# VectorE makes the low part of each batch's expert matrix, and attention's loop is written out

**Profile.** The page is one execution under the profiler, slowest core; times in us unless marked ns, Lnnn a source line. Parts: engine busy times, 40 slices in busy tenths (PEclk is TensorE's granted clock), DMA queues, the critical chain, the costliest instruction groups (busy, mean ns, idle before and its releaser), DMA issues. The chain is left out here.

```text
span 1682.5 us, 26275 instructions
## 1 busy us (share of the span) xinstructions
PE 1468.4 (87%) x8130; PEld 1236.8 (74%) x8130; DVE 1205.9 (72%) x2783; ACT 946.5 (56%) x2290; POOL 616.4 (37%) x596
## 2 busy tenths in 40 slices
PE   4899989999998999899999989999981647899997
PEld 3788878888887888788878878787861315777775
DVE  7777877777777777778777778777756226787652
ACT  6577767767766777677667667776740212232221
POOL 5435443553434453445434344534300013123100
PEclk9899999999999999999999999999995767999898
DMA  4302110111011120102111111000002231111000
GB/s 135 113 26 67 35 53 26 63 60 30 27 63 53 32 70 26 53 26 73 54 27 36 54 53 36 29 26 26 26 1 96 106 118 63 51 50 46 31 13 13
DMA packets 25550, 83.60 MB, mean 50 GB/s; under 512 B 7184, under 2 KB 8080, under 8 KB 21152
## 3 DMA queue, kind: packets, MB, share of 16 engines
q0 software_dynamic: 13600, 42.48, 8.2%
q1 hardware_dynamic: 11152, 38.90, 6.7%
q10 hardware_dynamic: 624, 0.15, 0.0%
HBM read 79.41 MB, written 2.10 MB: 48 GB/s over the span
## 5 line engine op out<-in xcount | busy, mean ns | idle before, releaser
L550 DVE CUSTOM_DVE_ANT_0 prob<-S,mask,rms 128x640 f32<-128x640 f32 x256 | 225.7, 882 | 162.3 <-PE S L663 162.2
L289 POOL DMA_INDIRECT kv_raw<-in_kv,rows x256 | 272.0, 1063 | 125.6 <-issue 62.5
L663 PE MATMUL S<-kT,qT 128*128 128x320 f32 x1536 | 286.5, 323 | 27.9 <-DVE kT L579 27.0
L663 PEld LDWEIGHTS S<-kT,qT 128*128 128x128 f32 x1536 | 245.3, 195 | 63.5 <-issue 51.0
L373 ACT ACTIVATE pT<-T 128x512 fp32r<-128x512 f32 x320 | 189.1, 591 | 168.9 <-PE T L685 168.5
L698 PE MATMUL O<-pT,vc 128*128 128x512 f32 x768 | 244.0, 426 | 20.3 <-DVE pT L540 20.1
L540 DVE TENSOR_TENSOR pT<-T,pT 128x512 fp32r<-128x512 f32 x320 | 220.6, 689 | 42.2 <-ACT pT L373 40.4
L303 POOL TENSOR_TENSOR vc<-kv_raw,vc 128x512 fp32r<-128x512 f32 x64 | 84.3, 1317 | 443.8 <-ACT vc L402 443.8
L714 PE MATMUL M<-wq,xT 128*128 128x512 f32 x768 | 214.2, 428 | 31.8 <-issue 14.1
L378 ACT ACTIVATE prob<-prob,nbias 128x640 f32<-128x640 f32 x256 | 211.6, 827 | 16.5 <-DVE nbias L550 11.3
L685 PE MATMUL T<-ident,prob 128*128 128x128 f32 x1280 | 197.4, 278 | 2.1 <-DVE prob L564 2.1
(11 more groups left out here) (296 smaller groups left out, 2349.4 us busy)
## 6 DMA issues: line engine op xcount, KB each, us to landing
wq_raw<-in_wq SPq DMA_DIRECT2D x8, 1024.0 KB, 4.9
wo_raw<-in_wo SPq DMA_DIRECT2D x8, 1024.0 KB, 4.8
wkv_raw<-in_wkv SPq DMA_DIRECT2D x8, 512.0 KB, 3.5
kv_raw<-in_kv,rows POOLq DMA_INDIRECT x256, 3.0
raw<-in_w SPq DMA_DIRECT2D x3, 1024.0 KB, 5.3
res<-in_x SPq DMA_DIRECT2D x8, 256.0 KB, 2.9
out_x<-osb SPq DMA_DIRECT2D x8, 256.0 KB, 2.7
wo_raw<-in_xT SPq DMA_DIRECT2D x4, 256.0 KB, 8.4
```

Source lines behind the costliest of these rows:

```text
L289: pool.indirect_dma_start(kv_raw[:, n.par, t, :], None, io["kv"], bass.IndirectOffsetOnAxis(ap=rows[:, n.c, t:t + 1], axis=0))\
L550: dve.tensor_tensor_reduce(prob[:, n.par, h, :].rearrange("p (a k) -> p a k", a=2), S[:, h % 2, :, 0:HALF], mask[:, n.c, :].rearrange("p ( ...
L663: ins = pe.matmul(S[:, h % 2, half, 0:HALF], qT[:, a, h * P:(h + 1) * P], kT[:, b, half * HALF:(half + 1) * HALF], start=(a == 0 and b == ...
```

**Old kernel.**

| what | value |
|---|---|
| time, median of 3 (lowest, highest) | 1681.8 us (1677.91, 1686.57) |
| the profiled execution: time, span | 1684.32 us, 1682.5 us |
| TensorE busy / VectorE / ScalarE / GpSimd | 87% / 72% / 56% / 37% |
| mean granted clock of TensorE | 0.934 |
| instructions | 26275 |
| chain that ended last, TensorE / VectorE | 14% / 6% |
| chain's largest VectorE lines (L1245, L1246) | 1% each |

**Task.**

```python
x = x + L0_ffn(L0_cond(x))   # paged attention, 32 query heads on 8 key heads; then q(x) @ q(W).T + bias with 32-blocks
x = x + L1_ffn(L1_cond(x))   # w = weight[adapter_ids]; einsum('bsi,boi->bso', x, w); then gated rank-8 experts
x = x + L2_ffn(L2_cond(x))   # LoRA linear; then linear + top-2 of 16 experts
x = x + L3_ffn(L3_cond(x))   # LoRA; then linear + Fourier update
# L1_cond: each batch has an expert matrix of its own, 512x512 f32, gathered by its id.
# L0_ffn quantises its input: scale = 2^(floor(log2(amax of 32)) - 8), q = round_e4m3(x / scale)
```

**Modification.** The two steps over batch a+1's expert matrix move: VectorE now subtracts to get the low part, behind `a_y`, and GpSimd keeps the gather. VectorE's `b_x2` now stands ahead of `q_round`. Before the first batch VectorE takes the low part of matrix 0 before it scales and rounds batch 0. Attention's middle steps are written out on every engine but SyncE.

```diff
@@ attention, run(eng, step)
             step(Step(None, 2), True, True, True, True)
-            with eng.Fori(0, NG - 1) as it:
-                for k in range(3, NB + 3):
-                    step(Step(it, k), True, True, True, True)
-            for k in range(STEPS - NB + 3, STEPS):
+            for k in range(3, STEPS):
                 step(Step(None, k), True, True, True, k + 1 < STEPS)
@@ feed_forward, GpSimd
-            def split_w1(b):
-                pool.wait_ge(z.w1_hi, b + 1)
-                pool.tensor_tensor(w1[:, 1, :, :], raw[:, :, :], w1[:, 0, :, :].bitcast(F32), ALU.subtract)\
-                    .then_inc(z.w1_lo, 1)
             gather_w1(0)
-            split_w1(0)
             for s in range(NB + 3):
                 a, b, d = s, s - 1, s - 3
                 if a + 1 < NB:
                     gather_w1(a + 1)
                 if 0 <= d < NB:
                     bias_3(d)
-                if a + 1 < NB:
-                    split_w1(a + 1)
                 if 0 <= b < NB:
                     bias_2(b)
@@ feed_forward, VectorE
+            def split_w1(b):
+                dve.wait_ge(z.w1_hi, b + 1)
+                lo(w1[:, 1, :, :], raw[:, :, :], w1[:, 0, :, :], z.w1_lo)
...
+            split_w1(0)
             q_scale(0)
             q_round(0)
             for s in range(NB + 3):
...
                 if a < NB:
                     a_y(a)
                 if a + 1 < NB:
-                    q_round(a + 1)
+                    split_w1(a + 1)
                 if 0 <= b < NB:
                     b_x2(b)
+                if a + 1 < NB:
+                    q_round(a + 1)
                 if a < NB:
                     b_top(a)
```

**Outcome.** Run time went down by 1.6%.

The changed kernel took 1655.4 us (median of 4, 1651.68 to 1655.82), the kernel before 1681.4 us beside it; the ratio is 0.9838, 95% interval 0.9809 to 0.9867. The profiled span fell from 1682.5 to 1653.6 us.

A forecast was written before the change was run, and what follows sets the result against it. The prediction took TensorE, busy 87% of the span, to bound both attention and feed-forward. Its terms, -15 - 13 + 8 - 2 = -22 us, gave 1660 us, range 1648 to 1672.

The forecast's parts named there:

- -15 us for the loop: Attention's loop: the summed term for writing out its middle steps, from -14 us, perhaps -16 with the restart.
- -7 for the feed-forward part: Feed-forward: -13 us for the ended wait for xb, +8 for the opening, -2 for the clock.
- The back-edges: Attention's loop: TensorE idles 2.0 to 2.6 us at each of six jumps back, 14.1 us in all; straight-line steps avoid it.
- The 17.8 us of a steady step: Attention: written-out steps take as long as steady loop steps, so no gain from constant waits, no loss from fetching code.
- The feared loss: Attention: straight-line code fetched during GpSimd gathers costs 56 steps 0.4 us each, +22 us, about 1684 us; slower got 0.03.
- TensorE's wait for the second residual: Feed-forward batches: TensorE's 2.08 us wait for xb's low half goes in 6 batches, -12 to -13 us.
- That VectorE does the pass in 2.29 us: Feed-forward: VectorE makes the low part in 2.29 us, less than the 3.0 + 1.0 us of stretching that goes.
- The late opening: Before the first feed-forward batch: VectorE waits for ScalarE, splits, then rounds; lin0 some 9 us later, 1 returned: +8 us.
- The clock: Feed-forward: up to 3 us more gained where the clock sags after TensorE's wait; -2 in the sum.

**Why the prediction came out inside its range.**

The main cause of the measured gain is the written-out loop. With that alone the kernel took 1661.2 us instead of 1677.6, 16.4 us less, of some 26 us in all; the feed-forward changes alone brought 4.9 us (1672.8 instead of 1677.7). By the recorded ratios, 0.9881 and 0.9961, these are 20 and 6.5 us, and their product is 0.984, that of the whole change. The prediction was 1660 us, 1648 to 1672, with -15 us for the loop and -7 for the feed-forward part; measured were 1655.4 us.

- The back-edges, forecast at -14 to -16 us: measured -16.4 by the medians, and in four traces with the loop written out the feed-forward part's setup ended 15.3 to 18.0 us earlier. Before, TensorE, VectorE and ScalarE stood still at each of the six jumps back, TensorE for 14.1 us in all before the query product, with no releaser, and the step behind a jump took 18.1 to 19.7 us instead of 17.7 to 17.8. The 17.8 us of a steady step stayed as it was, in the loop and written out, as forecast. That it is the jump itself is shown by seven loops of one round each, in which no branch is taken backwards: 1661.5 us. In the trace before, TensorE's branch took 3.34 to 3.99 us each of the six times that it jumped back and 0.08 us the time that it did not. Register arithmetic in the waits is ruled out by the steady steps, which have it in the loop and take no more time for it. Instruction packets agree: 174 in the kernel before, 123 written out and also 123 with one-round loops. The Trainium skill, Runtime: NRT & Kernel Launch, section Instruction fetch mechanics, says that a taken branch to code outside the fetched window makes the engine wait for a fetch; by the idle 2.0 to 2.6 us of TensorE at each jump and by the packets, the trace agrees.
- The feared loss, code fetched while GpSimd gathers, did not occur: steady steps took 17.75 us, at the same gathers. Its price was added up wrongly besides: 22 us on top of the forecast's 1660 are 1682 us, not 1684.
- TensorE's wait for the second residual, forecast to go for -12 to -13 us: it went in every steady batch (13.2 us in six before). The reason was told too broadly, however: the prediction added two causes, GpSimd's 4.59 us pass that stretches VectorE's rounding, and the order. The order does it alone. With only the residual moved ahead of the rounding and GpSimd's pass kept, the wait was gone and late batches took 28.8 us, against 30.6 us at the same full clock with the old order. With the split moved but the rounding still ahead, TensorE waited 1.4 us, late batches took 30.0 us at full clock, and the kernel had the ratio of the written-out loop alone (0.9887 beside 0.9881). Both together: 28.3 us a batch. So the move itself is worth 0.5 us a batch.
- That VectorE does the pass in 2.29 us where GpSimd needs 4.59: measured 2.28 to 2.29 us, but for one of the eight, which took 3.31 us beside GpSimd's bias addition. The Trainium skill, GPSIMD Engine Reference, section Elementwise — side-by-side cycle accounting, gives 2293 and 4497 ns for an f32 addition of 2048 elements; the traces agree, with these 2.28 to 2.29 us on VectorE and 4.49 to 4.60 us on GpSimd before.
- The late opening, forecast at 9 us late, +8 with 1 us returned: the mechanism was right and the size a little low. The first bias addition came 22.4 us after the setup's memset, not 12.4, +10.0 us, and the addition behind it returned 1.2 us (0.69 instead of 1.94). VectorE waited for the gather and ScalarE's high part (until 1367.3, 10.7 us after the memset, where the forecast took 9.9 from before), then split for 2.3 us, then scaled and rounded. The rounding itself ended 12.6 us later; 2.5 of these cost nothing, since before lin0 had to wait behind ScalarE's high part as well. The size goes with the time at which the gather lands: in five traces with the rounding first the opening took 10.6 to 13.1 us, in three with the split first 19.9 to 22.4. With the split behind batch 0's rounding the opening took 12.9 us and the kernel 1644.7 us.
- The clock, forecast at up to -3 us and put at -2: its size stays open. In the trace before, three late batches ran at a mean granted clock of 0.90 and took 33.8 us; the one ahead of them took 30.6 at 1.00. After, none of these did: 3 x 3.2 = 9.6 us. But with the same feed-forward code as before and only attention's loop changed, the last four periods were 30.6 us as well, in two traces. So part of the 28.9 us between the two profiled spans is this and not the change, and the medians, 26 us apart, are the better measure. Of four traces in which late batches kept a wait of 1.4 or 2.1 us the granted clock fell in two, of four without the wait in none; so ending the wait may spare some of it, but how much on average, no run shows.

That the total came near is partly luck. The loop brought somewhat more than its term. The feed-forward part brought less than its -7: 4.9 us by the medians, and from the setup's memset to the end 297.0 and 297.2 us in the two traces of the new code with the split first, against 300.8 and 300.6 us in the two of the old code with attention alone changed. The two errors pull apart. The intervals of the two ratios, 10 to 30 us for the loop and 2.5 to 10.7 us for the feed-forward part, would allow the forecast's 15 and 7 as well.

What stays open: why the granted clock falls in one execution and not in the next.

**What to carry to other kernels.**

If several engines idle together at a loop's end, with no releaser in the waits, suspect the jump back, as here, where writing it out brought 16.4 us; multiply the idle time by the trips and write the loop out, after looking for a stretch that is already written out to see that its steps are no longer. When an engine is late for the bottleneck, first try the order of its work: the swap of two pieces gave most of the steady gain that moving a pass to a faster engine was thought to need (28.8 us a batch, 28.3 with the move as well, 30.6 with neither). And look at the first round on its own: work that waits for a transfer must not be placed ahead of work that could run meanwhile.

**What was unexpected of the hardware.**

The same wait of 2.1 us of TensorE was followed in one run by a slower clock and in another not. Before, after such a wait, the product behind it took 2.82 us instead of 1.55 and the next 4.90 instead of 2.94, a mean of 0.90 of the 2.4 GHz level over the batch, so that part of it ran at the lower one:

```profile
1492.37 1.55 PE L1510 MATMUL C<-xb,la 128*128 128x128 f32 x12 [2.08 <-DVE xb L1220]
1493.77 2.94 PE L1510 MATMUL C<-we,pt 128*128 128x512 f32 x12
...
1522.97 2.82 PE L1510 MATMUL C<-xb,la 128*128 128x128 f32 x12 [2.08 <-DVE xb L1220]
1525.59 4.90 PE L1510 MATMUL C<-we,pt 128*128 128x512 f32 x12
```

In the run with the loop alone written out none of the four such waits in the last batches was followed by it, and none in the run with one-round loops. In the four traces in which the wait was absent, the last four periods were 28.3 to 29.0 us each. The drain of the changed kernel had one of its own: 26.05 us at 0.87 for the stretch that took 23.02 us at 1.00 before, which makes its drain 2.9 us longer. The kernel with the feed-forward changes alone had such a long drain too (83.8 us), the one with batch 0 rounded first had not (80.8 us).

VectorE's rounding instruction on one source (128x512) takes 0.43 us alone, 3.39 us beside GpSimd's subtraction and 1.5 us beside its bias addition: it does not slow by a share, it seems to wait until GpSimd's instruction ends. Beside the bias addition, with the split moved and the old order kept, GpSimd ends at 1507.17 + 1.43 = 1508.6 and the rounding at 1508.9; beside the subtraction, in the kernel before, these are 1518.0 and 1518.3. Why it waits, no run shows.

The jump back does not stop all engines alike. At each of the six, TensorE's branch took 3.34 to 3.99 us and VectorE's next instruction started 2.97 to 3.40 us after its branch, while GpSimd's started within 0.25 us.
